# A history-attention kernel: user maxima for four tiles at once, weighted sums eight tiles behind, eighteen row dots a tile on VectorE

## The diff under test

The maxima of the users are found for four tiles (seven units of four tiles, then the last two pairs as before), and the four exponentials follow one another. The weighted sums run eight tiles behind the masked sums instead of six, and x has eleven slots instead of ten. VectorE takes 18 row dots of a tile instead of 17 (tiles 2 to 6 and the last stay at 21). The products that VectorE's row dots write, and nobody reads, go round a ring of twelve buffers, with a wait for an earlier block of four at every fourth dot. The finish of a group comes about two pairs later, so that the third group's falls behind the last row dot. TensorE gets a few more keep-busy products in its first eight slots. The diff, without helpers that only rename pair to unit:

```diff
 NPAIR = NTILE // PAIR
 GP = 4
 NGROUP = NPAIR // GP
-SLOTS = 10
+SLOTS = 11
 PROWS = PAIR * ROWS
 CG = 4
 LONE_ROW_AFTER = ROWS // 2 - CG
 PUSERS = PAIR * TU
 SLOTS_OF_GROUP = GP * PAIR
 MEAN_AT = 2 * D
-WX_BEHIND = 6
+WX_BEHIND = 8
 LEAD = 7
 LAST_TILE = NTILE - 1
 ROWS_AHEAD = 4
 LAST_PAIR = NPAIR - 1
 FIRST_LONE = NTILE - 2 * PAIR
-KEPT_AT, FIRST_KEPT = 8, 4
+KEPT_AT, FIRST_KEPT, QUERY_AHEAD = 8, 4, 12
 HALF = 12
-LATE_PAIRS = 2
+QUAD = 2 * PAIR
+QUADS = (NPAIR - 2) // 2
 BIG, FLOOR, TINY = 3.0e38, -1.0e38, 1e-12
 Q32 = 32
 SCALE = float(D) ** -0.5
-DOTS, DOTS_LAST, MORE_DOTS = 17, 21, range(2, 7)
+RING, BLOCK = 12, 4
+DOTS, DOTS_LAST, MORE_DOTS = 18, 21, range(2, 7)
 GPROD = ROWS - DOTS
 POOL_IOTA = 6
 POOL_CONSTANTS = 20
-BUSY_FIRST, BUSY_LEAD, BUSY_LAST = 13, (6, 8, 7, 2, 3, 3), {NTILE - 4: 6}
+BUSY_FIRST, BUSY_LEAD, BUSY_LAST = 13, (6, 8, 7, 2, 3, 3, 3, 3), {NTILE - 4: 6}
...
-        junk_v = sb("junk_v", [P, PAIR, DOTS_LAST, D])
+        junk_v = sb("junk_v", [P, RING, D])
-        score = sb("score", [P, 2, PAIR, ROWS])
-        kept = sb("kept", [P, 2, PAIR, ROWS + 1])
+        score = sb("score", [P, GP, PAIR, ROWS])
+        kept = sb("kept", [P, 2, QUAD, ROWS + 1])
-        ex = sb("ex", [P, PAIR, ROWS])
+        ex = sb("ex", [P, QUAD, ROWS])
-        dots_done, gsums_done = sem("dots_done"), sem("gsums_done")
+        dots_done, gsums_done, junk_written = sem("dots_done"), sem("gsums_done"), sem("junk_written")
...
@@ -229,6 +231,30 @@
         def dots_of(n):
             return DOTS_LAST if n == LAST_TILE or n in MORE_DOTS else DOTS
+
+        def dots_ahead(n):
+
+            return sum(dots_of(m) for m in range(n))
+
+        def block_written(b):
+
+            ends = [dots_ahead(n + 1) for n in range(NTILE)]
+            end = (b + 1) * BLOCK
+            if end in ends:
+                return dots_done, ends.index(end) + 1
+            return junk_written, sum((c + 1) * BLOCK not in ends for c in range(b + 1))
+
+        def unit_of(s):
+
+            return s // 2 if s < 2 * QUADS else s - QUADS
+
+        def unit_first(u):
+
+            return QUAD * u if u <= QUADS else LAST_PAIR * PAIR
+
+        def unit_tiles(u):
+
+            return QUAD if u < QUADS else PAIR
         def masked_blocks(n):
...
@@ -409,10 +435,15 @@
                 w = n - WX_BEHIND + 1
                 if w == LAST_TILE - 1:
                     build_pblk(w, 1)
-                elif tile(w) and w % PAIR == 0 and w < FIRST_LONE:
+                elif tile(w) and w % PAIR == 0 and w < FIRST_LONE - PAIR:
                     build_pblk(w)
-                if i == 0 and has(g, 2, NGROUP):
+                if n == NTILE:
+                    build_pblk(FIRST_LONE - PAIR)
+                if i == 4 and has(g, 2, NGROUP) and g < NGROUP:
                     inverse_deviation(g - 2)
+                if n >= NTILE + WX_BEHIND:
+                    if n < NTILE + WX_BEHIND + 2:
+                        inverse_deviation(n - NTILE - WX_BEHIND + 2)
                 if tile(n + 2) and n % PAIR == 0:
                     build_mblk(n + 2)
                 if n == 2:
@@ -431,8 +462,8 @@
                     gather_context(2 * n + 1)
                 if n == LEAD - 1:
                     gather(0)
-                if i == 6 and 0 < g < NGROUP:
-                    gather(g)
+                if i == 0 and has(g, 2, NGROUP - 1):
+                    gather(g - 1)
             def gather_context(j):
...
@@ -547,6 +578,8 @@
                 pe.wait_ge(wsum_ready, g)
                 if g == 1:
                     pe.wait_ge(gate_ready, 1)
+                else:
+                    pe.wait_ge(user_ready, g - 1)
                 nc.tensor.matmul(ps_fin[:, 0:1], wsum_blk[:, :, :].rearrange("p t u -> p (t u)"), ones[:, :],
                                  start=True, stop=True).then_inc(den_done, 1)
@@ -561,16 +594,16 @@
                 w = n - WX_BEHIND
                 if tile(n):
                     masked_sums(n)
-                if n < NTILE and n >= FIRST_FOLD and (n - FIRST_FOLD) % (2 * PAIR) == 0:
+                if n <= NTILE and n >= FIRST_FOLD and (n - FIRST_FOLD) % (2 * PAIR) == 0:
                     fold_half((n - FIRST_FOLD) // (2 * PAIR))
-                if i == SLOTS_OF_GROUP - 1 and 0 < g < NGROUP:
-                    pe.wait_ge(half_copied, g * HALVES)
-                    turn_half((g - 1) * HALVES)
-                    turn_half((g - 1) * HALVES + 1)
+                if i == 1 and 1 < g <= NGROUP:
+                    pe.wait_ge(half_copied, (g - 1) * HALVES)
+                    turn_half((g - 2) * HALVES)
+                    turn_half((g - 2) * HALVES + 1)
                 if n == 0:
                     pe.wait_ge(ld_weights, 32)
                     nc.tensor.matmul(ps_group[:, 0:D], wq[:, :], wk[:, :], start=True, stop=True).then_inc(wqk_done, 1)
-                early = n < 2 * WX_BEHIND
+                early = n < QUERY_AHEAD
                 if early and tile(n - 1) and query_slot(n - 1) == n:
                     make_query(*divmod(n - 1, PAIR))
                 if tile(w):
@@ -583,19 +616,24 @@
                     make_mean(*divmod(n, PAIR))
                 if tile(n) and query_slot(n) == n:
                     make_query(*divmod(n, PAIR))
-                if n == NTILE + 3:
+                if n == NTILE + 5:
                     fold_half(HALVES * NGROUP - 2)
-                if n == NTILE + 5:
+                if n == NTILE + 7:
                     turn_half(HALVES * NGROUP - 2)
                     fold_half(HALVES * NGROUP - 1)
-                if n == NTILE + 6:
+                if n == NTILE + 8:
                     turn_half(HALVES * NGROUP - 1)
                 if i == 4 and 0 < g < NGROUP:
                     sum_weights(g)
-                if i == 7 and 0 < g:
-                    make_long(g)
-                if n < len(BUSY_LEAD):
+                if i == 1 and 1 < g <= NGROUP:
+                    make_long(g - 1)
+                if n == NTILE + 10:
+                    make_long(NGROUP)
+                if n < LEAD - 1:
                     keep_busy(ps_group[:, D:2 * D], BUSY_LEAD[n])
+                elif n < len(BUSY_LEAD):
+                    pe.wait_ge(mean_copied, n)
+                    keep_busy(wx_bank(*divmod(n - WX_BEHIND, PAIR))[:, 3 * D:4 * D], BUSY_LEAD[n])
                 if n == 5:
                     pe.wait_ge(ld_wv, 16)
                     nc.tensor.transpose(ps_group[:, 0:D], wv[:, :], ident[:, :]).then_inc(wv_turned, 1)
@@ -617,13 +655,13 @@
                 s, t = divmod(n, PAIR)
                 if a == 0:
-                    if has(s, 2):
-                        act.wait_ge(kept_ready, s - 1)
+                    if has(s, GP):
+                        act.wait_ge(kept_ready, unit_of(s - GP) + 1)
                     act.wait_ge(gprod_ready, s * PAIR + t + 1)
                 for r in range(a, b):
                     src = gprod[:, t, r * D:(r + 1) * D]
                     at_row = dots_of(n) + r
-                    ins = nc.scalar.activation(src, src, ACT.Copy, accum_out=score[:, s % 2, t, at_row:at_row + 1])
+                    ins = nc.scalar.activation(src, src, ACT.Copy, accum_out=score[:, s % GP, t, at_row:at_row + 1])
                 if b == ROWS - dots_of(n):
                     ins.then_inc(gsums_done, 1)
...
@@ -662,13 +700,15 @@
             def exponential(n):
                 s, t = divmod(n, PAIR)
-                act.wait_ge(nmax_ready, s + 1 + (t if s == LAST_PAIR else 0))
-                if has(s, 1):
-                    act.wait_ge(pblk_ready, weighted_blocks((s - 1) * PAIR + t))
+                u = unit_of(s)
+                j = n - unit_first(u)
+                act.wait_ge(nmax_ready, u + 1 + (t if s == LAST_PAIR else 0))
+                if n >= QUAD:
+                    act.wait_ge(pblk_ready, weighted_blocks(n - QUAD))
                 if s % GP == 0 and has(s, 1) and t == 0:
                     act.wait_ge(wsum_ready, s // GP)
                 i = (s % GP) * PAIR + t
-                nc.scalar.activation(ex[:, t, :], kept[:, s % 2, t, 0:ROWS], ACT.Exp, bias=nmax_p[:, s % 2, t:t + 1],
+                nc.scalar.activation(ex[:, n % QUAD, :], kept[:, u % 2, j, 0:ROWS], ACT.Exp, bias=nmax_p[:, u % 2, j:j + 1],
                                      accum_out=wsum[:, i:i + 1]).then_inc(exp_done, 1)
             def log_decay():
...
@@ -705,9 +745,6 @@
                 copy_query(n)
                 if n == 2:
                     log_decay()
-                if n == 2 * PAIR:
-                    exponential(0)
-                    exponential(1)
                 if tile(n - 1):
                     sum_products(n - 1, 0, ROWS - dots_of(n - 1))
@@ -722,32 +759,30 @@
                     exponential(n - 4)
                 if n == NTILE + 2:
                     sum_products(LAST_TILE, 0, ROWS - DOTS_LAST)
-                if n == NTILE + 3:
+                if n == NTILE + 4:
                     exponential(LAST_TILE - 1)
```

(139 more changed lines are left out.)

## The program it belongs to

```python
maskf = hist_mask.astype(dt)
alpha = jax.nn.softplus(decay_alpha) + 1e-06
decay = jnp.exp(-alpha * hist_age_hours) * maskf
mean_hist = (hist_items * maskf[..., None]).sum(1) / (maskf.sum(1, keepdims=True) + 1e-06)
q = mean_hist @ Wq.T
k = jnp.einsum('btd,ed->bte', hist_items, Wk)
v = jnp.einsum('btd,ed->bte', hist_items, Wv)
scores = jnp.einsum('bd,btd->bt', q, k) * scale + jnp.log(decay + 1e-12)
scores = jnp.where(hist_mask, scores, -jnp.inf)
attn = jax.nn.softmax(scores, axis=-1)
long_term = jnp.einsum('bt,btd->bd', attn, v)
...
short_term = (hist_items * lk[..., None]).sum(1) / denom        # lk: the last 5 valid rows
g = jax.nn.sigmoid(ctx @ gate_w.T + gate_b)                     # ctx: their mean popularity and age
user = g * short_term + (1.0 - g) * long_term
return (user - mu) / jnp.sqrt(var + 1e-05) * ln_gamma + ln_beta
```

## The kernel as it stood

| | before |
|---|---|
| median of 3 runs | 176.97 us (176.54 to 180.63) |
| the profiled execution, its own time | 176.69 us |
| its span in the trace | 175.0 us |
| VectorE busy | 156.7 us (90% of the span) |
| TensorE matmul busy | 151.3 us (86%) |
| GpSimd busy | 138.5 us (79%) |
| ScalarE busy | 116.8 us (67%) |
| mean granted TensorE clock | 0.959 of full speed |

### One profiled run, no edit

The page is one execution under the profiler, slowest core; times in us unless marked ns, Lnnn a source line. Parts: engine busy times, 40 slices in busy tenths (PEclk is TensorE's granted clock), DMA queues, the critical chain, the costliest instruction groups (busy, mean ns, idle before and its releaser), DMA issues. The chain is left out here.

```text
span 175.0 us, 8198 instructions
## 1 busy us (share of the span) xinstructions
PE 151.3 (86%) x2821; PEld 117.9 (67%) x2821; DVE 156.7 (90%) x1329; ACT 116.8 (67%) x674; POOL 138.5 (79%) x110
## 2 busy tenths in 40 slices
PE   5966588878999999989996999989997999789880
PEld 5845558666777777776775776857786887456650
DVE  4689354999999999999999999999999999999843
ACT  2020527756357888787888889896889898958420
POOL 5748482889798979799989899999999996976101
PEclk9999876999999999999999999999999999969995
DMA  4899999999999999999999999999999950110000
GB/s 88 291 415 413 316 416 408 413 405 398 419 377 352 431 416 405 422 430 408 400 364 408 369 363 409 421 392 404 371 395 418 418 208 4 19 61 0 21 2 15
DMA packets 8009, 55.49 MB, mean 317 GB/s; under 512 B 2080, under 2 KB 3360, under 8 KB 4000
## 3 DMA queue, kind: packets, MB, share of 16 engines
q1 hardware_dynamic: 7152, 53.59, 77.1%
q0 software_dynamic: 576, 1.33, 2.5%
q10 hardware_dynamic: 240, 0.05, 0.2%
HBM read 54.70 MB, written 0.26 MB: 314 GB/s over the span
## 5 line engine op out<-in xcount | busy, mean ns | idle before, releaser
L969 DVE SCALAR_TENSOR_TENSOR junk_v<-x,ps_query 128x128 f32<-128x128 f32 x568 | 125.9, 280 | 7.0 <-ACT query L660 6.9
L357 POOL TENSOR_TENSOR gprod<-x,query 128x1024 f32<-128x1024 f32 (+1 forms) x32 | 69.6, 2174 | 12.1 <-ACT query L660 10.7
L626 ACT ACTIVATE gprod<-gprod 128x128 f32<-128x128 f32 x232 | 68.6, 303 | 9.4 <-POOL gprod L357 8.4
L457 PE MATMUL ps_acc<-x,mblk 128*16 128x128 f32 x1600 | 56.7, 275 | 4.8 <-issue 2.6
L465 PE MATMUL ps_acc<-x,pblk 128*32 128x256 f32 x768 | 52.5, 388 | 2.7 <-POOL pblk L345 1.7
L457 PEld LDWEIGHTS ps_acc<-x,mblk 128*16 128x16 f32 x1600 | 45.0, 97 | 8.9 <-issue 5.6
L969 DVE DVE_READ_ACCUMULATOR junk_v<-x,ps_query 128x1 f32 x568 | 47.0, 83 | 0.0
L626 ACT ACTIVATION_READ_ACCUMULATOR gprod<-gprod 128x1 f32 x232 | 45.0, 194 | 0.0
L465 PEld LDWEIGHTS ps_acc<-x,pblk 128*32 128x32 f32 x768 | 28.4, 111 | 14.4 <-ACT wx L645 3.0
L345 POOL TENSOR_TENSOR pblk<-own,ex 128x800 f32<-128x800 f32 (+1 forms) x17 | 24.3, 1434 | 3.5 <-ACT ex L671 3.4
L334 POOL TENSOR_TENSOR mblk<-own,mask_f 128x800 f32<-128x800 f32 (+1 forms) x17 | 25.0, 1473 | 0.2
(11 more groups left out here) (117 smaller groups left out, 134.9 us busy)
## 6 DMA issues: line engine op xcount, KB each, us to landing
x<-in_r_hist_items_dram SPq DMA_DIRECT2D x31, 1600.0 KB, 10.1
x<-in_r_hist_items_dram SPq DMA_DIRECT2D x1, 832.0 KB, 7.8
x<-in_r_hist_items_dram SPq DMA_DIRECT2D x1, 768.0 KB, 5.9
decay_s<-in_r_hist_age_hours_dram SPq DMA_DIRECT2D x4, 100.0 KB
out_dram<-y SPq DMA_DIRECT2D x4, 64.0 KB, 5.2
mask_u<-in_r_hist_mask_dram SPq DMA_DIRECT2D x1, 100.0 KB, 6.9
wq<-in_L_rec_Wq_dram SPq DMA_DIRECT2D x1, 64.0 KB, 7.2
wk<-in_L_rec_Wk_dram SPq DMA_DIRECT2D x1, 64.0 KB, 7.3
```

The lines of the kernel that those rows point to most:

```text
L357: nc.gpsimd.tensor_tensor(gprod[:, t, 0:k * D].rearrange("p (r d) -> p r d", d=D), rows(at(s, t), ROWS - k, ROWS), query[:, s % 2, t, :].u ...
L457: ins = nc.tensor.matmul(dst[c:c + TU, 0:D], blk[:, s % 2, t, m, :], x[:, at(s, t), m * D:(m + 1) * D], start=(m < CG), stop=(m >= ROWS - CG))
L626: ins = nc.scalar.activation(src, src, ACT.Copy, accum_out=score[:, s % 2, t, at_row:at_row + 1])
L969: ins = V.scalar_tensor_tensor(out=junk_v[:, t, r, :], in0=x[:, at(s, t), r * D:(r + 1) * D], scalar=1.0, in1=c_query[t], op0=ALU.mult, op ...
```

## Timing with the edit

Run time went up by 7.1%.

| | before | after |
|---|---|---|
| median of 10 runs | 176.99 us | 189.89 us |
| ratio after to before | | 1.0715, 95% interval 1.0682 to 1.0747 |
| span of the profiled execution | 175.0 us | 193.2 us (its own time 194.98 us) |
| VectorE busy | 156.7 us | 160.1 us |
| TensorE matmul busy | 151.3 us | 158.1 us |

The kernel became 7.15% slower, about 12.7 us. The profiled execution after is one of its slower ones (195.0 us against a median of 189.9 us), so sizes are taken from the ratios, and its trace shows only where the time lies. It lies in two places: the last row dot ends later, and the tail behind it is longer.

What follows compares the result with a forecast made beforehand. The prediction took VectorE to bound the kernel from about 40 us on. It summed 177.0 - 0.3 (stretch) + 0.3 (tail) - 0.7 (lead) to near 176.3 us, and forecast 176.2 us, range 173.0 to 179.5.

Steps and rivals of the forecast that it cites:

- one slot of prefetch less costs slack, not time: Loads of x: three tiles ahead instead of four cost no time, as no engine is seen waiting for x.
- TensorE's idle time and slow clock in the tail mostly absorb the two more weighted sums: Tail on TensorE: two more sums of about 1.5 us each mostly vanish in a 1.75 us wait and a 2.59 us sum.
- the 0.3 us of the forecast: Tail: VectorE also finishes the third group, some 2 us, against a wait of 2.23 us, so +0.3 us.
- VectorE's stretch comes to -0.3 us: Full stretch of VectorE: more dots, fewer maxima operations and the third group's finish leaving (about -1.9 us) sum to about -0.3 us.
- the lead: Start of the kernel: added keep-busy products may hold the clock, 0.83 between 20 and 40 us, counted as -0.7 us.
- +5.4 for the dots: VectorE's stretch: 26 tiles get 18 row dots instead of 17, at 0.21 us each, +5.4 us.
- -4.2 for the maxima: VectorE's stretch: user maxima run for 10 units instead of 17, about 0.6 us a unit, -4.2 us.
- +0.4 for their width: VectorE's stretch: wider operands of the maxima give back perhaps 0.4 us of their saving.
- four exponentials in a row that hold up the query: ScalarE: they delay the query's copy, so VectorE waits about 0.7 us in each of six runs of four tiles.
- The rival: Slower ending, about 182 us, from exponentials holding up the query's copy and a queued tail; slower by over 2% given 0.13.
- Its other half, a tail queued on TensorE: Tail in the slower case: work queues on TensorE by 2 us, part of the way to about 182 us.

## Looking back

### Why the prediction was wrong

The prediction was 176.2 us, between 173.0 and 179.5 us (its own terms add up to 176.3 us). Measured were 189.89 us against 176.99 us before, a ratio of 1.0715 (1.0682 to 1.0747).

**The main cause is the longer lag of the weighted sums.** A lag of eight tiles instead of six, with one slot of x more instead of two, costs one tile of prefetch, and the same lag leaves two more weighted sums, with a group's copies among them, for the tail behind VectorE's last row dot. With a twelfth slot, and one copy of ScalarE moved ahead of two exponentials, the changed kernel's excess fell from 7.15% to 2.56% (1.015 to 1.0361 as a ratio); in the traces the last row dot then ended at 164.7 us instead of 173.2 us, and the tail was 15.4 us instead of 20.0 us. Each alone brought less: with the slot alone the kernel took 1.051 times the time before (1.039 to 1.0631), with the copy alone 1.0534 times (1.0407 to 1.0661). The lag itself was never put back to six in the changed kernel; what is shown is what its two consequences cost.

**Forecast: one slot of prefetch less costs slack, not time.** This is the step that failed first. The ground given for it, that no engine was seen waiting for x, was true of the kernel before from 40 us on (TensorE's two waits, 2.0 us, lie in the first 20 us), but tells only that four tiles ahead were enough, not by how much. The DMA share near 1, from which the prediction took no cost, should have been read as the warning: the loads had no idle time to catch up with, since a tile takes 1.64 MB / 395 GB/s = 4.1 us of them (the mean rate between 80 and 140 us) and TensorE's masked sums follow one another in nearly that time (their starts lie 3.7 to 4.0 us apart between 135 and 147 us). The kernel before with nine slots of x instead of ten, and no other edit, took 3.33% longer (1.89 to 4.77%), and its last row dot ended 5.4 us later. The loop is: a load can be issued when a weighted sum ends, and it lands 8 to 11 us later in the chain of waits. The masked sum three tiles on, which needs it, is only two whole slots of TensorE's work away, about 8 us, since the weighted sum ends near the end of its own slot; four tiles ahead leave three slots, about 12 us. In addition all slots are full before the first is freed: in the changed kernel the first weighted sum ended at 57.1 us instead of 46.3 us, the eleven loads had landed by then, and between 40 and 60 us the DMA share fell from 0.99 to 0.79. With twelve slots it is 1.01 again. The Trainium skill, page Perfetto Trace Analysis, section Optimization Strategy, says that a gap which repeats on the engine that should be saturated can mean too few buffers for the next tile; with the copy of ScalarE moved in both kernels, VectorE was busy for 19.44 of 20 us between 80 and 100 us with eleven slots and for 20.00 us with twelve, which agrees.

**Forecast: TensorE's idle time and slow clock in the tail mostly absorb the two more weighted sums.** Wrong. TensorE's idle time there lies ahead of the first weighted sum behind the last masked sum (that of tile 26 before, of tile 24 now) and, with it, ahead of query 31, the last one; TensorE takes its work in the order of the program, and the sums of tiles 25 to 31 are queued behind both. The tail behind the last row dot grew from 11.3 to 20.0 us in the trace, not by the 0.3 us of the forecast. The largest single wait in it, 4.46 us, wasn't seen at all: ScalarE's copy of half a group's folded sums, which TensorE turns next, now stood behind the exponentials of tiles 28 and 29, which wait for maxima of VectorE. With that copy moved ahead of them the tail was 15.4 us. Two more waits, for the same group's turn and product, make 1.6 us of the rest in the trace (13.8 us with twelve slots, the copy moved and these two later), which the times alone don't separate (1.0208 against 1.0256). What then stays is 2.5 us, and two sums of 1.6 us stand against it: from the start of the last query to the start of the last weighted sum TensorE took 13.9 us, against 9.7 us in the kernel before, with six weighted sums between instead of four. That these two are all of the rest was argued from the timeline, not run by itself.

**Forecast: VectorE's stretch comes to -0.3 us, and the lead (the first 40 us, with more products to keep TensorE's clock up) gives 0.7 us.** With twelve slots and the copy moved, the last dot ended at 164.7 us instead of 163.7 us: +1.0 us, not -1.0 us. VectorE's busy time grew by 2.7 us (159.4 against 156.7 us in all), where +5.4 for the dots, -4.2 for the maxima and +0.4 for their width made +1.6 us. So VectorE's work was put about 1 us too low; which part of it wasn't sought. The lead gave less than counted: between 20 and 40 us VectorE waited 6.3 us for queries instead of 6.9 us and was busy for 15.33 us instead of 15.12 us, at a granted clock of 0.93 instead of 0.83.

**Forecast: if it ends slower, then most by four exponentials in a row that hold up the query.** The rival named a wait for queries behind the exponentials, and there are such waits (6.4 us in the changed kernel behind the first 40 us), but with twelve slots and the copy moved, the four exponentials still in a row, VectorE was full from 80 to 140 us. So the waits came with the late loads and not with the exponentials. Its other half, a tail queued on TensorE, was right in kind and too small: 2 us against 8.7 us in the traces.

**That the 18th dot isn't to blame** was tested too: with 17 dots and all else as changed the kernel took 1.0722 times the time before (1.0593 to 1.085). VectorE was busy 5.4 us less (154.7 against 160.1 us) and waited 2.0 us more for queries, and the time didn't fall.

### What to carry to other kernels

With slots that are freed by a late consumer, the prefetch is the slots less the consumer's lag. Count it before and after, in whole slots of work between the end of the consumer and the start of the user of the load, and set that against the time from issue to landing (here about 8 us against 8 to 11 us). Where the DMA share is near 1 take the loss of a tile for time until a run shows otherwise. The absence of a wait for a load doesn't say how far it was from one: the cheapest test is the old kernel with one slot less. A longer lag is also paid once more at the end, where an in-order engine has that many more tiles queued behind the last query, and where every copy that moved by two slots may come to stand behind something that waits.

### What the runs showed of the hardware

The clock turned a wait into a dearer one. In the changed kernel with twelve slots TensorE had no work for 4.49 us in the tail; the turn of four products behind that took 1.12 us and the weighted sum 2.79 us. With the copy moved as well the wait was 0.82 us, and they took 0.66 and 1.50 us. The granted clock between 160 and 175 us was 0.77 in the first and 1.00 in the second, so in the first it was for part of the time at the lower of the two levels, 1.2 of 2.4 GHz. The Trainium skill, page TensorE: Matmul & The Clock Gate, part 1, says that "the default state is throttled, and activity releases the throttle"; the two timelines agree, the same sum being 1.3 us dearer behind the longer wait. So the moved copy shortened the wait by 3.7 us and the tail by 4.2 us (19.6 to 15.4 us). The same was seen in mid-kernel with twelve slots: behind a stop of 2.68 us at 122 us a weighted sum took 2.79 us, and the granted clock between 125 and 130 us was 0.66. The kernel before had such a slow sum too, 2.59 us behind a wait of 1.75 us, while in the changed kernel a stop of 1.78 us within a masked sum (until 146.24 us) was followed by a weighted sum of 1.56 us at a granted clock of 1.00, so the length of one wait alone doesn't foretell the clock.
